# Moving the last block of the first chunk behind the start of the second, in a message-passing chain on one core

**Profile.** How to read it: one execution, slowest core, us unless ns; L and a number is a source line. 1 busy time by engine, 2 the same in 40 slices (tenths; PEclk the granted TensorE clock), 3 DMA queues, 4 the chain that set the end, 5 groups by cost and what they waited for, 6 DMA issues and landing times.

```text
span 1692.9 us, 22282 instructions
## 1 busy us (share of the span) xinstructions
PE 1572.2 (93%) x9259; PEld 894.2 (53%) x9259; DVE 829.5 (49%) x1652; ACT 444.5 (26%) x928; POOL 70.1 (4%) x109
## 2 busy tenths in 40 slices
PE   4687898999999999999998999689999999999996
PEld 3533555656554655465555555345555555555553
DVE  7787896646778652261136112754432233334333
ACT  2444544434001400150015000822221111221111
POOL 1001200000000000000000000000102211000000
PEclk8798999999999999999999999899999999999999
DMA  7794342672444064414442556656444444566700
GB/s 169 268 287 130 96 143 71 206 217 81 145 139 136 1 218 140 137 63 149 136 136 69 167 136 136 152 125 148 136 136 136 136 136 136 136 137 136 167 23 23
DMA packets 358618, 230.27 MB, mean 136 GB/s; under 512 B 178909, under 2 KB 353168, under 8 KB 356717
## 3 DMA queue, kind: packets, MB, share of 16 engines
q1 hardware_dynamic: 357500, 226.36, 45.8%
q0 software_dynamic: 1008, 2.41, 0.5%
HBM read 153.75 MB, written 34.43 MB: 111 GB/s over the span
## 4 chain that ended last, share of the span: by engine, by line
PE 79%; DVE 7%; ACT 3%; issue 2%; DMA 1%; SPq 0%; DVEq 0%; ACTq 0%
PE ps L1673 64%; PE ps L1690 5%; PE ps L1977 4%; PE ps L1657 4%; PE ps L1818 2%; DVE adj L1331 1%; DVE adj L1362 1%; DVE adj L1103 1%; DVE adj L1365 1%; ACT adj L977 1%; DVE dop L1096 1%; DVE adj L1106 1%; ACT adj L987 0%; DVE work L1045 0%; ACT adj L813 0%
## 5 line engine op out<-in xcount | busy, mean ns | idle before, releaser
L1673 PE MATMUL ps<-adj,work 128*128 128x448 f16 x4802 | 954.7, 354 | 7.3 <-DVE work L1045 4.6
L1673 PEld LDWEIGHTS ps<-adj,work 128*128 128x128 f16 x4802 | 470.4, 99 | 423.4 <-issue 10.9
L1673 PE MATMUL ps<-adj 128*128 128x448 f16 x1372 | 262.2, 352 | 0.0
L1673 PEld LDWEIGHTS ps<-adj 128*128 128x128 f16 x1372 | 134.1, 98 | 123.4 <-issue 0.4
L1103 DVE TENSOR_TENSOR adj<-ps,adj 128x448 f32<-128x448 f32 x70 | 43.5, 621 | 312.5 <-PE ps L1673 312.4
L813 ACT ACTIVATE adj<-adj,fcol 128x448 f32<-128x448 f32 x70 | 46.4, 667 | 472.5 <-DVE adj L1106 472.5
L1045 DVE SCALAR_TENSOR_TENSOR work<-ps,work 128x448 f16<-128x448 f32 (+2 forms) x70 | 41.0, 627 | 231.9 <-ACT work L1021 231.0
L1331 DVE TENSOR_TENSOR adj<-adj 128x2048 f16<-128x2048 f16 x98 | 103.7, 1104 | 44.6 <-PE ps L1818 44.5
L879 ACT ACTIVATE adj<-ps 128x400 f16<-128x400 f32 x196 | 92.8, 502 | 107.4 <-PE ps L1818 107.3
L1818 PE MATMUL ps<-adj 128*128 128x100 f16 x784 | 95.9, 269 | 23.4 <-DVE adj L1331 12.7
L1657 PE MATMUL ps<-adj,work 128*128 128x256 f16 (+1 forms) x732 | 96.4, 290 | 18.8 <-DVE work L1089 17.6
(11 more groups left out here) (176 smaller groups left out, 951.1 us busy)
## 6 DMA issues: line engine op xcount, KB each, us to landing
adj<-adj_dram SPq DMA_DIRECT2D x42, 2800.0 KB, 10.0
adj_dram<-adj SPq DMA_DIRECT2D x7, 2800.0 KB, 10.4
adj<-slo_row SPq DMA_DIRECT2D x13, 1024.0 KB, 8.8
att_table<-adj SPq DMA_DIRECT2D x2, 3328.0 KB, 19.9
adj<-in_x SPq DMA_DIRECT2D x8, 640.0 KB, 8.3
adj<-shi_row SPq DMA_DIRECT2D x26, 128.0 KB, 6.8
adj<-in_L_gnn_mlp_w SPq DMA_DIRECT2D x10, 256.0 KB, 7.4
key_table<-adj SPq DMA_DIRECT2D x1, 1664.0 KB
```

Of the source, the lines that this page charges most:

```text
L1673: last = T.matmul(acc[g % 2][h], part[:, a, b, h * P:(h + 1) * P], slot(g)[:, b, :], start=(b == 0 and a == 0), stop=ends)
```

**Starting point.**

| what | value |
|---|---|
| time, median of 3 | 1694.43 us (1694.36 to 1700.02) |
| the profiled execution, its own time | 1694.7 us |
| its span in the trace | 1692.9 us |
| PE busy | 1572.2 us (93%) |
| DVE busy | 829.5 us (49%) |
| ACT busy | 444.5 us (26%) |
| PE / DVE busy, 140 to 165 us | 15.13 / 16.26 of 25 us |
| PE / DVE busy, 165 to 187 us | 17.42 / 19.97 of 22 us |
| PE / DVE busy, 187 to 226 us | 35.09 / 34.67 of 39 us |
| PE / DVE busy, 226 to 265 us | 32.76 / 34.88 of 39 us |
| PE / DVE busy, 265 to 297 us | 32.00 / 19.30 of 32 us |

**Task.**

```
deg  = segment_sum(ones, col);  dinv = where(deg > 0, deg ** -0.5, 0)
norm = dinv[row] * dinv[col]
for l in range(5):
    edge_fea = concatenate([edge_attr[:, 3:] @ ew1[l], edge_attr[:, 0:3] @ ew2[l]], axis=-1)
    agg = segment_sum(norm[:, None] * (h[row] + edge_fea), col)
    h = relu(concatenate([h, agg], axis=1) @ mlp_w[l] + mlp_b[l])
    h = batch_norm(h)           # over the nodes; relu after it in all layers but the last
```

**Modification.** Block 24 of chunk 0 is left out of chunk 0's loop and multiplied in chunk 1's loop, ahead of its block 6. `lin_product(1)` moves from block 5 to block 16. VectorE writes ring (1,3) ahead of the first score mask and sum, the second mask and `es_low(0)` come later, and three of chunk 2's rings move against `scale_out(0)` and its statistics. ScalarE does `es_high(0)` after the first windows of chunk 2, and `lin_out(0, 0)` two batches later.

```diff
+LATE = 6
@@ ScalarE
                 for k in range(NBAT):
                     keep_windows(1, k)
-                    if k == 4:
-                        es_high(0, S_ES / S_TAB)
+                    if k == 5:
                         spread_att(2)
...
-                        if k == 0:
+                        if k == (2 if q == 2 else 0):
                             lin_out(0, q - 2)
...
+                        if q == 2 and k == 0:
+                            es_high(0, S_ES / S_TAB)
@@ VectorE
                 ring(1, 0)
                 ring(1, 1)
                 ring(1, 2)
+                ring(1, 3)
                 es_mask(0)
                 es_sum(0)
-                ring(1, 3)
                 ring(1, 4)
-                es_mask(1)
                 ring(1, 5)
                 ring(1, 6)
+                es_mask(1)
+                ring(2, 0)
                 es_low(0)
-                ring(2, 0)
                 es_sum(1)
                 es_mask(2)
                 ring(2, 1)
+                ring(2, 2)
                 dve.wait_ge(bc_in, 16)
                 scale_out(0)
-                ring(2, 2)
+                ring(2, 3)
                 chunk_stats(0, 0)
-                ring(2, 3)
                 es_low(1)
                 ring(2, 4)
@@ TensorE
                     for b in range(first, NB):
+                        if g == 0 and b == NB - 1:
+                            continue
+                        if g == 1 and b == LATE:
+                            es_rows(0)
+                            block(0, NB - 1, parts, last_block=True)
                         if b == NB - 1:
                             es_rows(g)
                         block(g, b, parts, last_block=(b == NB - 1))
                         if b - first < span:
                             windows(g + 1, groups(b - first, span))
-                        if b == max(first, GB):
+                        if b == (16 if g == 1 else max(first, GB)):
                             lin_product(g)
```

**Outcome.** About level: a run takes 0.46% more time than it did.

| kernel | median us | runs | ratio to the kernel before, 95% interval |
|---|---|---|---|
| before | 1695.59 | 6 | 1 |
| changed | 1705.34 | 6 | 1.0046 (1.0036 to 1.0056) |
| changed, a second time, beside other runs of the kernel before (1695.72) | 1704.33 | 5 | 1.0056 (1.0042 to 1.007) |

The change makes the kernel slower by about half a per cent: 0.0046 of 1695.6 is 7.8 us. The two medians of the first set lie 9.75 us apart, those of the second 8.61.

What follows compares the result with a forecast made beforehand. VectorE and TensorE were taken to bind each other from 150 to 220 us, TensorE alone after 265. Terms -2.1 -1.7 +3.8 +2.3, less perhaps a microsecond, gave about +1.3 us: 1695.7 us, range 1690.5 to 1699.5.

Steps and rivals of the forecast that it cites:

- Where the change acts: Between 150 and 220 us VectorE and TensorE bind each other; after 265 us TensorE alone sets the time.
- The gain: Early part, up to chunk 1's start: -2.1 and -1.7 us, putting TensorE some 4 us ahead.
- the early ring: Ring (1,3), written before the first mask, takes 2.1 us off TensorE's 8.55 us wait at 166.30.
- the wait for the placed score rows: At chunk 0's end, TensorE's 1.71 us wait for the placed rows goes.
- TensorE's lead: At chunk 1's start TensorE is some 4 us ahead of the kernel before.
- The waits for block 24: Ahead of scaling chunk 0, VectorE waits almost 4 us for block 24; with the statistics' wait, +3.8 us.
- the lead about zero by ring (2,4): By chunk 2's ring (2,4), waits for block 24 and the statistics leave a lead of about zero.
- The linear product of chunk 1 behind the window that waits for ring (2,5): At block 16, its 2.45 us don't fill TensorE's wait but delay windows VectorE waits for at 210.57: +2.3 us.
- The sum: Whole change: -2.1 -1.7 +3.8 +2.3, less perhaps a microsecond, about +1.3 us, 1695.7 us.
- the microsecond for a surviving lead: Perhaps a microsecond taken off the sum where a lead survives; no single place named.
- The chances: Whole kernel: 2% faster by over 0.5%, 95% within 0.5%, 3% slower by over 0.5%.
- The slower end that I named: Late placing, later product and one more stalled ring each cost in full, 6.4 + 2.5 us: 1703.5 us.

**Why the prediction missed.**

The main cause of the measured outcome: three pieces of work were moved so late that VectorE waits for them or for what stands behind them. These are the linear product of chunk 1 (now behind the window that waits for a ring), the splitting of chunk 0's score rows and chunk 0's output, both on ScalarE. With all three moved forward again, and the rest of the change kept, the kernel took 1693.3 us, 0.9985 of the kernel before, where the change took 1704 to 1705 us, 1.0046 and 1.0056 of it.

- Where the change acts. I had VectorE and TensorE bind each other from 150 to 220 us, with TensorE alone in charge later. Right: in all versions the time from ring (3,0) to chunk 3's linear product is 53.9 to 55.6 us, and what the versions lose or gain lies almost wholly ahead of it, between 150 and 220 us. (Ring (3,0) is the first of the seven buffers of comparisons that VectorE writes for chunk 3.)
- The gain. I gave the early ring, ring (1,3) written ahead of the first score mask, 2.1 us, and the wait for the placed score rows at the end of chunk 0 another 1.7, and had TensorE some 4 us ahead at chunk 1's start. TensorE's lead was real: counted from the end of the first score sum and without block 24, which was left out there, it came to chunk 2's first window 4.1 us earlier. But it then waited 2.01 us for ring (2,1), and VectorE, which the next waits depend on, was only 1.9 us ahead when it was ready to scale chunk 0. So the 1.7 us belonged to TensorE alone, and no run shows them as a gain in time. The early ring was worth more than its own length: alone in the old kernel it took 3.0 us off the way to the scaling of chunk 0, and the time to 1692.27 us, 0.9978 of before (0.9970 to 0.9987).
- The waits for block 24 (the last block of chunk 0, multiplied in chunk 1) and for the statistics of chunk 0, together 3.8 us, with the lead about zero by ring (2,4), the fifth ring of chunk 2. This is the first mis-sized term. VectorE waited 4.98 us for block 24 and 3.51 us for the statistics, 8.5 us in all, and stood 4.0 us behind, not level, at ring (2,4) (37.36 against 33.33 us, counted from the ring that follows the first score sum). That is 4.0 and not 8.5, as the lead of 1.9 us and two waits of the old kernel, 2.08 and 0.56 us, came off. I had the placed rows at 188.8 us, from a split at about 182 and a placing of 6.4 us; the split was at 183.88, the placing took 7.2, and block 24 started at 191.75. With the score rows split where they had been, VectorE's wait for block 24 was 2.54 us. The output by ScalarE, which I knew to be two batches later, I let cost next to nothing: with it one batch sooner the whole wait ahead of the statistics was gone, and 3.1 to 3.5 us of that stretch with it.
- The linear product of chunk 1 behind the window that waits for ring (2,5), 2.3 us of delay from a product of 2.45. This is the second mis-sized term. The place was right: it runs after TensorE's wait, not in it, and VectorE waits for what follows. The stretch from ring (2,5) to ring (3,0) grew from 5.37 to 9.95 us (9.33 in a second trace), so the product cost 4.6 and 4.0 us. It took 4.66 us, not 2.45, since the granted clock from 210 to 218 us was 0.57. With the product ahead of block 16, before that wait, it took 2.45 us and the stretch was 5.38 us. The step that failed here is pricing a matmul behind a wait by its duration in a trace where the clock was 1.00.
- A slow product appears once more, in chunk 2: 3.83 us, 1.4 us over its 2.45. That term I did not have. It was absent in the second trace of the same kernel (2.45 us), so the change does not always bring it; three of the five traces with at least two of the late placements have it, none of the other three.
- The sum: -2.1 -1.7 +3.8 +2.3 and a microsecond off was to be +1.3 us. Measured was +7.8 us by the ratio (6.1 to 9.5 by its interval) and 9.75 by the medians, outside the range that ended at 1699.5 us. From the start of the count the changed kernel lost 4.0 us up to ring (2,4), where I had about nothing, 4.6 us from ring (2,5) to ring (3,0), where I had 2.3, and 1.4 us behind it. Of the microsecond for a surviving lead the trace shows nothing.
- The chances. Slower by under half a per cent is what the first set gives (1.0046, with an interval that reaches 1.0056); the second set, at 1.0056, lies beyond it. So that reading neither held nor fell clearly.
- The slower end that I named, 1703.5 us from a late placing of 6.4 and a late product of 2.5 us each at full cost (which from 1694.4 makes 1703.3), is close in the number, and that is luck. The late rows cost 1.9 to 2.8 us ahead of the scaling, the product 4.0 to 4.6, and the late output, 3.1 to 3.5 us, was not in it.

The Trainium skill, in "TensorE: Matmul & The Clock Gate", section "Part 1: The HAM clock gate", has the array's clock follow how busy TensorE was lately, with the levels 1.2 and 2.4 GHz. The trace agrees: twelve equal matmuls took 4.66 us after a 3.82 us wait and 2.45 us where no wait of that length stood before them. The same page, section "Architectural detail", has ScalarE and VectorE take their instructions strictly in order. That agrees with 4.98, 3.51 and 5.80 us for which VectorE stood still, with rings and score sums of its own behind the waiting instruction.

**What to carry to other kernels.**

Work that can be done at any time belongs ahead of the instruction that waits, not behind it: behind it, it prolongs the wait of whoever waits for the next step (5.80 us ahead of ring (3,0), against 1.23 with the product moved forward), and here TensorE ran it at the lower clock as well. When a wait is taken away by moving its consumer, follow the producers too: here the consumer moved by six blocks, and the producers on ScalarE were moved later by more than the room that gave (TensorE came to block 24 8.1 us later, its rows were there 9.2 us later). A change of several parts can hold a gain and a larger loss; the early ring alone (0.9978) and the whole change with its three late pieces moved forward (0.9985) showed both. A lead of one engine is a gain only if the engine that it waits for next has it too: TensorE was 4.1 us ahead and waited 2.01 of them for VectorE.

**What the runs showed of the hardware.**

- The clock fell after waits that I had taken for short. Right after a wait of 2.78 us the six block matmuls that followed took 2.42 us in the changed kernel; after 1.78 us, in the kernel with only the product moved, six took 1.31 us, and the next four block matmuls 1.67, where four take 0.94 at full clock.
- The length of the last wait doesn't decide it. After a wait of 1.71 us, with chunk 0's output sooner, twelve matmuls took 4.09 us; after 1.70 us, in the kernel before, the next block's four took 0.94. Chunk 2's product stood one group of window matmuls behind a wait of 2.20 to 2.22 us in all eight traces, and took 3.77 to 3.93 us in three of them and 2.45 in five.
- One instruction sequence gave executions in which the waits' sum differed by 3.3 us (110.41 and 107.10 us). The products of chunks 1 and 2 alone, 4.66 and 3.83 us in the one and 4.14 and 2.45 in the other, are 1.9 us of it. Medians of the same kernel lay 1 us apart, 1705.34 and 1704.33.
